# Attention scores on two 64-row halves of the array, with the PSUM banks cut anew

### What is the reference?

```python
# x (4, 256, 512), ctx (4, 1601, 512); 32 heads, 8 key heads, head dimension 16
q = (layernorm(x) @ Wq) ...            # (b, 32, 256, 16)
k, v = (ctx @ Wk) ..., (ctx @ Wv) ...  # (b, 8, 1601, 16), each for 4 heads
scores = einsum('bhqd,bhkd->bhqk', q, k) * 16 ** -0.5
probs = softmax(scores, axis=-1)
x = x + (einsum('bhqk,bhkd->bhqd', probs, v) ...) @ Wo
x = x + moe_ffn(layernorm(x))          # 16 experts, the two best of each row
```

### Which lines change?

Both operands hold 50 rows (three products of parts, 48, and the two rows of the maximum) twice, at rows 0 and 64: the lower half has query columns 0 to 511, the upper 512 to 1023. A score matmul uses one half of the rows and writes one bank; three such banks go round, and the exponential takes 512 columns. Two pieces, one of each half, fill two banks and are reduced by one instruction; there are two such pairs of banks. All pieces of a slot stand ahead of its value product. Operands are loaded by ten transfers a group in place of six, the maximum is stored by four in place of two. The first group's pieces, during the projections, stay single.

```diff
-ZROW, MROW = 64, 96
-SROWS = MROW + 2
+KROWS = 3 * HD
+SROWS = KROWS + 2
+HALF = QC // 2
+ROWS = 64
...
-    score_bank = [k.bank[:, 2 * i:2 * i + 2, :].rearrange("p b n -> p (b n)") for i in range(2)]
-    pv_bank = k.bank[:, 4, 0:S]
-    row_bank = [k.bank[:, 5 + i, :] for i in range(3)]
+    score_bank = [k.bank[:, i, :] for i in range(3)]
+    pv_bank = k.bank[:, 3, 0:S]
+    row_bank = [k.bank[:, 4 + 2 * i:6 + 2 * i, :] for i in range(2)]
...
-        return range(UNITS * part // TILES, UNITS * (part + 1) // TILES)
+        return range(PAIRS * part // TILES, PAIRS * (part + 1) // TILES)
...
     def load(sp, h, i):
...
-        for part in range(2):
-            sp.dma_start(ks[i][2 * HD * part:2 * HD * (part + 1), :].bitcast(F32),
-                         k.k_dram[part, bass.ds(HD * g, HD), :].partition_broadcast(2)
-                         ).then_inc(loaded[i], 16)
-            src = k.q_dram[part, bass.ds(REP * HD * g, REP * HD), :].rearrange("(h d) q -> d h q", h=REP)
-            for row in (HD * part, HD * (part + 2)):
-                sp.dma_start(qs[i][row:row + HD, :].bitcast(F32).rearrange("d (h q) -> d h q", h=REP),
-                             src).then_inc(loaded[i], 16)
+        for half in range(2):
+            at = ROWS * half
+            for row, part, n in ((0, 0, 2), (2 * HD, 1, 1)):
+                sp.dma_start(ks[i][at + row:at + row + n * HD, :].bitcast(F32),
+                             k.k_dram[part, bass.ds(HD * g, HD), :].partition_broadcast(n)
+                             ).then_inc(loaded[i], 16)
+            for row, part in ((0, 0), (HD, 1), (2 * HD, 0)):
+                src = k.q_dram[part, bass.ds(REP * HD * g + HALF // S * HD * half, HALF // S * HD), :]
+                sp.dma_start(qs[i][at + row:at + row + HD, :].bitcast(F32).rearrange("d (h q) -> d h q", q=S),
+                             src.rearrange("(h d) q -> d h q", d=HD)).then_inc(loaded[i], 16)
...
             for n, src in enumerate((max_hi, max_lo)):
-                row = MROW + n
-                sp.dma_start(qs[i % FOUR][row:row + 1, :].bitcast(F32).rearrange("o (j q) -> o j q", j=NQ),
-                             src[i % 2][:].bitcast(F32)).then_inc(max_loaded[i % FOUR], 16)
+                for half in range(2):
+                    row = ROWS * half + KROWS + n
+                    sp.dma_start(qs[i % FOUR][row:row + 1, :].bitcast(F32).rearrange("o (j q) -> o j q", q=P),
+                                 src[i % 2][NQ // 2 * half:NQ // 2 * (half + 1), :].bitcast(F32)
+                                 ).then_inc(max_loaded[i % FOUR], 16)
...
-        pe.matmul(bank[:, 0:PIECE], qs[i % FOUR][0:MROW, P * j:P * (j + 1)],
-                  ks[i % FOUR][0:MROW, STARTS[piece]:STARTS[piece] + PIECE],
-                  start=True, stop=True).then_inc(rows_ready, 1)
+        for half in range(2):
+            j, piece, half = piece_of(2 * step + half)
+            rows = slice(ROWS * half, ROWS * half + KROWS)
+            mm = pe.matmul(bank[:, half, 0:PIECE], qs[i % FOUR][rows, P * j:P * (j + 1)],
+                           ks[i % FOUR][rows, STARTS[piece]:STARTS[piece] + PIECE], start=True, stop=True)
+        mm.then_inc(rows_ready, 1)
...
             for half in range(2):
-                mm = pe.matmul(score_bank[s % 2][0:keys(t), 512 * half:512 * (half + 1)],
-                               ks[i % FOUR][0:SROWS, P * t:P * t + keys(t)],
-                               qs[i % FOUR][0:SROWS, 512 * half:512 * (half + 1)], start=True, stop=True)
-            mm.then_inc(scores_ready, 1)
+                n = 2 * (TILES * i + t) + half
+                if n >= HALVES:
+                    pe.wait_ge(probs_ready, HALVES * h + n - 1)
+                elif n >= 3:
+                    pe.wait_ge(probs_ready, HALVES * h + n - 2)
+                pe.matmul(score_bank[n % HALVES % 3][0:keys(t), :],
+                          ks[i % FOUR][ROWS * half:ROWS * half + SROWS, P * t:P * t + keys(t)],
+                          qs[i % FOUR][ROWS * half:ROWS * half + SROWS, :], start=True, stop=True
+                          ).then_inc(scores_ready, 1)
...
-            for g, ii, step in steps[:1]:
+            for g, ii, step in steps:
                 rows_step(g, ii, step, last and ii == FOUR - 1)
             p_v(h, *divmod(TILES * i + t - 1, TILES))
-            for g, ii, step in steps[1:]:
-                rows_step(g, ii, step, last and ii == FOUR - 1)
...
-            nc.scalar.activation(probs[s % FOUR][0:keys(t), :], score_bank[s % 2][0:keys(t), :], ACT.Exp,
-                                 scale=HD ** -0.5).then_inc(probs_ready, 1)
+            for half in range(2):
+                n = 2 * s + half
+                act.wait_ge(scores_ready, HALVES * h + n + 1)
+                nc.scalar.activation(probs[s % FOUR][0:keys(t), HALF * half:HALF * (half + 1)],
+                                     score_bank[n % HALVES % 3][0:keys(t), :], ACT.Exp, scale=HD ** -0.5
+                                     ).then_inc(probs_ready, 1)
...
-        nc.vector.tensor_reduce(piece_max[i % 2][:, step:step + 1], bank[:, 0:PIECE], AX.X, ALU.max
+        both = piece_max[i % 2][:].rearrange("p (h n) -> p h n", h=2)
+        nc.vector.tensor_reduce(both[:, :, step:step + 1], bank[:, :, 0:PIECE], AX.X, ALU.max
                                 ).then_inc(rows_free, 1)
```

More of the change, by code:

```diff
@@ L41 @@
 UNITS = NQ * PIECES
+PAIRS = UNITS // 2
 FOUR = 4
@@ L63 @@
 AT_WT = AT_XN + 32 * KB
+AT_PROBS = AT_WORK + 44672
 AT_GATE = 181 * KB
@@ L305, in row @@
             if step is not None:
-                k.rows_step_pe(pe, 0, 0, step)
+                k.early_step_pe(pe, step)
         def turn_ctx(b, r, some, between=None):
@@ L477, in row @@
             if step is not None:
-                k.rows_step_dve(dve, 0, 0, step)
+                k.early_step_dve(dve, step)
         def turn_ctx(b, r, some, between=None):
@@ L577, in operands @@
         ks[i] = sb(f"ks{i}", [P, SK], F32R)
-        qs[i] = sb(f"qs{i}", [P, QC], F32R)
+        qs[i] = sb(f"qs{i}", [P, HALF], F32R)
     operands(0)
@@ L586, in attend @@
     assert base[0] - k_base(nc) <= AT_EARLY_END
-    assert base[0] - k_base(nc) >= AT_RES
     operands(2)
-    assert base[0] - k_base(nc) >= AT_XN
+    assert base[0] - k_base(nc) <= AT_XN
+    base[0] = k_base(nc) + AT_XN
     operands(3)
+    base[0] = k_base(nc) + AT_PROBS
     vg = [sb(f"vg{i}", [P, TILES, 2 * HD], F32) for i in range(2)]
@@ L633, in attend @@
     TURNS = GROUPS // FOUR
+    LOADS = 16 * 10
     MOVES = 16 * (REP + 1)
-    FIXED = 3 * FOUR + 4
+    HALVES = 2 * FOUR * TILES
+    FIXED = 2 * FOUR + 4
     AHEAD = TILES + 6
@@ L662, in index, with early_bank_of @@
         if step == "max":
[L663 to L673, removed]
+            return UNITS + (PAIRS + 1) * g + (3 if not last else 0)
+        return UNITS + (PAIRS + 1) * (g - 1) + step + (step >= 3)
+    def early_bank_of(step):
+        return early_bank[0 if step < ONE_BANK else 1 + (step - ONE_BANK) % 3]
     def first_rows(do):
@@ L710, in turn_slots, with piece_of @@
         return [divmod(s, TILES) for s in range(1, FOUR * TILES + (0 if last else 1))]
+    def piece_of(step):
+        j, piece = divmod(step // 2, PIECES)
+        return j, piece, step % 2
     def stage1_done(engine):
@@ L720, in fix_rows @@
     def fix_rows(pool, i):
[L721 to L724, removed]
+        for low in (32, 96):
+            nc.gpsimd.memset(ks[i][low:low + 32, :].bitcast(F32), 1.0).then_inc(fixed_rows, 1)
+        pool.wait_ge(fixed_rows, 2 * (i + 1))
     def gpsimd(pool):
@@ L791, in load @@
         g = FOUR * h + i
-        for part in range(2):
-            sp.dma_start(ks[i][2 * HD * part:2 * HD * (part + 1), :].bitcast(F32),
-                         k.k_dram[part, bass.ds(HD * g, HD), :].partition_broadcast(2)
-                         ).then_inc(loaded[i], 16)
-            src = k.q_dram[part, bass.ds(REP * HD * g, REP * HD), :].rearrange("(h d) q -> d h q", h=REP)
-            for row in (HD * part, HD * (part + 2)):
-                sp.dma_start(qs[i][row:row + HD, :].bitcast(F32).rearrange("d (h q) -> d h q", h=REP),
-                             src).then_inc(loaded[i], 16)
+        if isinstance(h, int) and h == 0:
+            sp.wait_ge(fixed_rows, 2 * (i + 1))
+        for half in range(2):
[8 more added lines that the diff above has]
+                             src.rearrange("(h d) q -> d h q", d=HD)).then_inc(loaded[i], 16)
     def sync(sp):
@@ L850, in group @@
             put_max(FOUR * h + i + 1, i + 1)
-            sp.wait_ge(scores_ready, TILES * (FOUR * h + i + 1))
+            sp.wait_ge(scores_ready, 2 * TILES * (FOUR * h + i + 1))
             load(sp, h + 1, i)
@@ L869, in sync @@
             if i == FOUR - 1:
-                sp.wait_ge(scores_ready, TILES * (GROUPS - 1) + 1)
+                sp.wait_ge(scores_ready, 2 * TILES * (GROUPS - 1) + 1)
```

(81 more changed lines are left out.)

### What did one profiled run look like?

How to read it: one execution, slowest core, us unless ns; L and a number is a source line. 1 busy time by engine, 2 the same in 40 slices (tenths; PEclk the granted TensorE clock), 3 DMA queues, 4 the chain that set the end, 5 groups by cost and what they waited for, 6 DMA issues and landing times.

```text
span 1120.1 us, 21007 instructions
## 1 busy us (share of the span) xinstructions
PE 1045.8 (93%) x7136; PEld 667.8 (60%) x7136; DVE 748.7 (67%) x1474; ACT 536.1 (48%) x661; POOL 86.5 (8%) x144
## 2 busy tenths in 40 slices
PE   5999489499999999999999999999999999989998
PEld 4788377355545545555554554554555554879997
DVE  5544157378858878876887887887788886843433
ACT  2344132256646656654665665665566667221111
POOL 6300002200000100010010010000001010100000
PEclk8999779699969999996999999999899999989999
DMA  4665526201000110110110111011010102000001
GB/s 169 203 205 177 169 84 238 77 24 32 29 29 28 55 36 27 38 46 18 40 42 29 37 50 32 27 47 42 26 39 30 31 14 80 13 1 20 19 0 39
DMA packets 45625, 65.41 MB, mean 58 GB/s; under 512 B 9572, under 2 KB 27620, under 8 KB 45560
## 3 DMA queue, kind: packets, MB, share of 16 engines
q1 hardware_dynamic: 45560, 64.70, 18.2%
HBM read 49.20 MB, written 13.11 MB: 56 GB/s over the span
## 4 chain that ended last, share of the span: by engine, by line
PE 86%; DVE 5%; DMA 3%; issue 3%; SPq 1%; ACT 1%; DVEq 0%; ACTq 0%
PE psum L894 23%; PE psum L919 21%; PE psum L91 20%; PE psum L907 17%; DMA tok<-in_ctx_dram 2%; PE psum L319 2%; DVE piece_max L1022 2%; DVE tok L520 1%; DMA qs<-max_lo 1%; SPq L807 1%; PE psum L887 1%; SPq L798 0%; DVE stats L512 0%; DVE tokTlo L470 0%; PE psum L370 0%
## 5 line engine op out<-in xcount | busy, mean ns | idle before, releaser
L1022 DVE TENSOR_REDUCE piece_max<-psum 128x1 f32<-128x402 f32 x1024 | 554.6, 571 | 173.6 <-PE psum L894 160.8
L987 ACT ACTIVATE probs<-psum 128x1024 f32<-128x1024 f32 (+1 forms) x416 | 425.6, 1023 | 309.1 <-PE psum L907 309.1
L894 PE MATMUL psum<-ks,qs 96*128 96x402 f32 x1024 | 379.5, 400 | 13.5 <-DVE piece_max L1022 13.1
L894 PEld LDWEIGHTS psum<-ks,qs 96*128 96x128 f32 x1024 | 184.1, 194 | 199.6 <-DVE piece_max L1022 122.0
L907 PE MATMUL psum<-qs,ks 98*128 98x512 f32 (+1 forms) x832 | 270.8, 407 | 15.4 <-DMA qs<-max_lo 15.4
L919 PE MATMUL psum<-probs,vg 128*32 128x256 f32 (+1 forms) x3328 | 273.1, 401 | 0.8 <-ACT probs L987 0.5
L907 PEld LDWEIGHTS psum<-qs,ks 98*128 98x128 f32 (+1 forms) x832 | 156.7, 193 | 24.4 <-issue 22.9
L919 PEld LDWEIGHTS psum<-probs,vg 128*32 128x32 f32 (+1 forms) x3328 | 66.5, 109 | 135.6 <-issue 124.8
L470 DVE TENSOR_TENSOR tokTlo<-psum,tokThi 128x512 fp32r<-128x512 f32 (+1 forms) x60 | 38.2, 668 | 47.8 <-ACT tokThi L395 47.4
L740 POOL COPY vg<-v 128x192 f32 (+1 forms) x64 | 15.3, 269 | 652.7 <-PE psum L919 652.7
L1453 DVE SCALAR_TENSOR_TENSOR gated<-tanh,psum 128x256 f32<-128x256 f32 x28 | 11.8, 421 | 72.1 <-ACT tanh L1427 72.1
(11 more groups left out here) (151 smaller groups left out, 743.8 us busy)
## 6 DMA issues: line engine op xcount, KB each, us to landing
ks<-k_parts SPq DMA_DIRECT2D x64, 200.1 KB
tok<-in_ctx_dram SPq DMA_DIRECT2D x12, 1024.0 KB, 5.5
qs<-q_parts SPq DMA_DIRECT2D x128, 64.0 KB
k_parts<-outhi SPq DMA_DIRECT2D x12, 256.0 KB, 2.2
k_parts<-outlo SPq DMA_DIRECT2D x12, 256.0 KB, 2.7
tok<-in_x_dram SPq DMA_DIRECT2D x2, 1024.0 KB, 5.4
q_parts<-outhi SPq DMA_DIRECT2D x8, 256.0 KB, 2.6
q_parts<-outlo SPq DMA_DIRECT2D x8, 256.0 KB, 2.8
```

The source lines that it names most:

```text
L894: pe.matmul(bank[:, 0:PIECE], qs[i % FOUR][0:MROW, P * j:P * (j + 1)], ks[i % FOUR][0:MROW, STARTS[piece]:STARTS[piece] + PIECE], start=Tr ...
L987: nc.scalar.activation(probs[s % FOUR][0:keys(t), :], score_bank[s % 2][0:keys(t), :], ACT.Exp, scale=HD ** -0.5).then_inc(probs_ready, 1)
L1022: nc.vector.tensor_reduce(piece_max[i % 2][:, step:step + 1], bank[:, 0:PIECE], AX.X, ALU.max).then_inc(rows_free, 1)
```

### What were the times without the change?

| | before |
|---|---|
| time, median of three | 1145.43 us |
| profiled execution, span | 1120.1 us |
| granted clock, mean over the span | 0.951 |
| busy: TensorE, VectorE, ScalarE | 1045.8, 748.7, 536.1 us |
| from 549.86 to 571.73 us (one group): TensorE, VectorE, ScalarE busy | 21.87, 17.91, 13.57 us |
| the same stretch: granted clock | 1.00 |
| exponentials of 128 keys, 128x1024 | 384, 1023 ns each |
| stores of the maximum, time in the queue | about 0.7 us each |

### Did it help?

The kernel now needs 4.7% less time.

The changed kernel takes 1096.74 us, the median of four runs (1080.76 to 1132.88), against 1142.49 us for the kernel before beside it. The ratio is 0.953, with a 95% interval of 0.943 to 0.964: faster by 4.7%. The ratio compares only the quicker runs of each kernel, while the medians of all runs differ by 4.0% (45.75 us); the four runs differ mostly by TensorE's mean clock, from 0.864 in the quickest to 0.812 in the slowest.

The account below looks back on a forecast made before the run. The prediction took TensorE, busy all of a 21.87 us group, to bound the loop. 25 groups gaining about 2.1 us (52) less seven losing about 2.4 (17) gave 35 us net: 1108 us, range 1045 to 1165.

Parts of the forecast that it names:

- 52 us gained less 17 lost: Attention loop: 25 groups gain about 2.1 us each, seven lose about 2.4 each; 35 us net.
- TensorE bounds the loop, and the overlap is worth 0.42 us a slot: Attention slots: TensorE, busy 1.68 us a slot, falls to about 1.3 as two 64-row halves stream side by side.
- A group of 18.2 us at the full clock, with VectorE and ScalarE next: Attention group of 13 slots: 21.87 us falls by 3.6, with VectorE at 16.8 us and ScalarE at 16.
- The maximum's stores come late: 1.5 us in ordinary groups, 6 us with the replication: Operand queue: scores wait about 1.5 us for the maximum's stores, some 6 us in one group of four, with the replication.
- The case for slower: Attention loop: halves don't overlap, groups stay at 21.9 us, waits of 25x1.5+7x6 come on top: about 1215 us; chance 0.20.

### Why was the prediction right, and where its steps were not?

The time, 1096.74 us, lies 11 us from the 1108 forecast (the forecast's own terms, 52 us gained less 17 lost, give 1110). The overlap and the late stores are there as forecast, but that their sum came out is luck: an ordinary group gained twice what was forecast, the stalls cost far more because TensorE's clock fell behind them, and the loop's turn gave back time that the forecast didn't count.

**TensorE bounds the loop, and the overlap is worth 0.42 us a slot.** Right. With both halves' matmuls put on the same rows a group took 39.33 us; with the halves apart it took 28.40; both at 1.2 GHz with TensorE never idle. The 10.93 us between them are 0.84 us a slot, twice 0.42 at half the rate. At 2.4 GHz a group with both matmuls of a pair over all rows, so without overlap, took 21.98 us, and one with overlap and no wait 17.05: 0.38 us a slot. The Trainium skill, "TensorEngine Tiling (Array Packing)", section "Theoretical Speedup", gives up to 2x for a contraction of at most 64; the trace agrees, by the 0.84 us.

**A group of 18.2 us at the full clock, with VectorE and ScalarE next.** Nearly right: 17.8 to 17.9 us with a short wait for the maximum, 17.05 without it, of which VectorE is busy 16. But TensorE is still busy for 16.95 of the 17.05 us, so it goes on setting the pace, with VectorE just below it. The paired reduce took 991 ns (1.0 us forecast), half an exponential 595 ns (0.60).

**The maximum's stores come late: 1.5 us in ordinary groups, 6 us with the replication.** Right in kind, too large. Finding the maximum two slots earlier took ordinary groups from 17.85 to 17.1 us, so the wait was 0.8; a group with the replication took 21.1, 4.0 over 17.05. The forecast blamed the added transfers, ten loads for six and four stores for two. They are the smaller part: from the first load to the end of the maximum's last store the queue took 19.0 us before (549.86 to 568.88 us of the trace) and 20.8 after (437.96 to 458.79), 1.8 more, while a group without waits became 4.8 us shorter (17.05 for 21.87). With the measured sizes the forecast's own sum would have been 25x4.0 + 7x0.8, about 106 us of gain; 46 were measured (30 between the two profiled executions).

**What the sum left out.** First and largest, the clock: behind the stalls it fell from 2.4 to 1.2 GHz, and over 20 groups the mean clock went from 0.97 to 0.81. With only the replication's wait moved to the next group, that next group, although it took over the wait, went from 23.85 us at 0.66 to 17.86 at 1.00, and the kernel from 1096.7 to 1035.1 us. With the stalls left as they are and score matmuls of 64 rows in place of 50, the added ones multiplying zeros, the kernel took 1037.6 us. Second, VectorE waited some 2.5 us a turn for the sums ahead of its reciprocal: moved to a later slot, alone, 1066.1 us. Third, in the other direction: the kernel before lost 2.4 to 10 us in the first group of every turn, by a pause of 2.04 us in VectorE's stream of instructions and the falls of the clock behind some; no version with the changed code has it.

**The main cause of the 4.7%, outright.** The overlap shortens each group by 4 us at the full clock, over 100 us in all, and the stalls that a 22 us group used to hide, with the falls of the clock behind them, take nearly all of it back (22.16 us a group over 20 groups); what is left is about what the kernel gains with no overlap at all, at the turn of the loop. That is shown by the changed kernel with both matmuls of a pair on all rows, so that nothing streams side by side: full clock and 21.98 us in every group, 1103.1 us against 1144.9 for the kernel before beside it. Its groups are no shorter than the 21.87 us of before; its gain comes with the turn, 22.05 us there in place of 24.3 to 32, which over 20 groups made the old mean 23.10. And that the overlap's gain was given back, not missing, is shown by the versions without the stalls: 958.2 us with four waits moved, 953.0 with 64 rows as well, ratios 0.839 (0.833 to 0.845) and 0.835 (0.831 to 0.839) to the kernel before.

**The case for slower**, halves that don't overlap with the waits on top (1215 us; its own terms, 25x1.5 + 7x6 on 1145, give 1225), put the danger in the wrong place. Without overlap and with the clock up, the waits hide: 1103.1 us with 114 rows at work. A clock that stays down was the danger: without overlap and with 50 rows at work the kernel took 1642.9 us, and with PSUM cut as before and 50 rows, the halves overlapping and the waits repaired, 1242.6.

Open: why the pause at the turn is gone. Only writing the counts of the old kernel in the new form left it as it was (1138.9 us, ratio 1.000, 0.993 to 1.007). The halves' order, the pieces ahead of the value product and VectorE's shorter loop weren't tried one by one on the old kernel.

### What carries over to other kernels?

When an engine that bounds a loop is made quicker, list every transfer and queue wait whose slack was measured in the old length of the loop: here a group of 22 us hid what one of 17 us did not, and moving four waits brought 138 us where the change itself had brought 46. On TensorE price a stall with the groups behind it, by their granted clock, and not by its own length. Where a matmul uses part of the array's rows, filling more of them with zeros cost no time here (17.05 us a group with 50 rows and with 64) and kept the clock up: it was worth 59 us in the kernel with the stalls, and a steadier time in the one without. It is a cheap thing to try.

### What did the runs show of the hardware?

A TensorE that never idles can run at 1.2 GHz for a whole loop. With score matmuls over 50 rows and pieces over 48 the granted clock was 0.50 in every group of the loop, TensorE busy 39.33 of 39.33 us; with 114 and 112 rows and the same matmuls it was 1.00 in every group (21.98 of 21.98 us). With overlapping halves and PSUM cut as before it stood at 0.50 until some 856 us with 50-row scores and until some 303 us with 64-row ones. The scores of the kernel before had 98 rows (four products of parts in 64 of them; the change keeps three, in 48), and its groups ran at 1.00 outside the loop's turns. The Trainium skill, "TensorE: Matmul & The Clock Gate", section "What's actually happening", has the gate set "based on how busy the PE has been recently". Read as time busy, that doesn't tell these runs apart; in them the rows given to the matmuls made the difference, zeros among them, and the measurement decides. That the clock falls behind stalls agrees with the page: 3.8 us of standing came ahead of the group at 0.66. It also fell after a wait of 0.77 us (a group of 26.78 us at 0.56), while in the kernel before two stands of 0.9 us at one turn left it at 1.00 (24.34 us).

The replication's store (16 KB) kept its queue waiting for 7.8 us behind ten operand loads (443.55 to 451.33 in one turn) and for 9.1 us behind six in the kernel before (553.56 to 562.62), and everything issued later in that queue with it. A wait of that length costs nothing as long as the group is longer than the queue's work.
